# A graph block on one core: the aggregates' first half issued behind the convolution's last product, and its low part behind the convolution's

**Trace summary.** One profiled execution on the slowest core, in us unless ns is written; L12 is line 12 of the kernel. 1 busy time (PEld: TensorE's weight loads), 2 busy tenths in 40 slices (PEclk: granted clock), 3 DMA queues, 4 the chain that ended last, 5 costly groups with the idle time before them and its releaser, 6 DMA issues.

```text
span 327.2 us, 5822 instructions
## 1 busy us (share of the span) xinstructions
PE 293.0 (90%) x2025; PEld 267.5 (82%) x2025; DVE 256.3 (78%) x615; ACT 181.6 (55%) x332; POOL 21.3 (7%) x33
## 2 busy tenths in 40 slices
PE   5568666998999999999999999999999999999961
PEld 4468666788998899889988999889988998899860
DVE  5578988798989688968898598959896887764552
ACT  1495087698526854596529752885368554430430
POOL 6200100020002000200020000200020000000000
PEclk9599959999999999999999999999999999999995
DMA  7980019455039300941076204830192001001001
GB/s 185 255 180 2 0 43 219 127 134 124 2 74 192 116 9 5 231 120 33 2 167 139 81 2 103 174 111 0 50 207 69 0 26 41 3 0 49 18 10 54
DMA packets 28320, 27.45 MB, mean 84 GB/s; under 512 B 2532, under 2 KB 19956, under 8 KB 28164
## 3 DMA queue, kind: packets, MB, share of 16 engines
q1 hardware_dynamic: 27536, 26.75, 34.8%
q0 software_dynamic: 160, 0.07, 0.6%
q10 hardware_dynamic: 596, 0.27, 0.3%
HBM read 22.88 MB, written 4.19 MB: 83 GB/s over the span
## 4 chain that ended last, share of the span: by engine, by line
PE 75%; DVE 11%; issue 6%; ACT 4%; POOL 2%; DVEq 0%; POOLq 0%
PE bank L1022 20%; PE bank L1024 20%; PE bank L1023 20%; PE bank L1127 4%; PE bank L1098 4%; PE bank L1187 2%; DVE adj_T L723 2%; PE bank L1075 2%; PE bank L1117 1%; DVE edge_m L729 1%; DVE w_lo L820 1%; ACT w_hi L372 1%; PE bank L1108 1%; DVE place L827 1%; POOL rstd L333 1%
## 5 line engine op out<-in xcount | busy, mean ns | idle before, releaser
L1022 PE MATMUL bank<-a_hi,w_hi 128*128 128x248 f32 (+2 forms) x328 | 95.3, 290 | 4.6 <-DVE a_lo L669 2.6
L1023 PE MATMUL bank<-a_lo,w_hi 128*128 128x248 f32 (+2 forms) x328 | 92.0, 280 | 0.0
L1024 PE MATMUL bank<-a_hi,w_lo 128*128 128x248 f32 (+2 forms) x328 | 91.9, 280 | 0.0
L1022 PEld LDWEIGHTS bank<-a_hi,w_hi 128*128 128x128 f32 x328 | 62.9, 192 | 6.0 <-ACT w_hi L372 2.8
L1023 PEld LDWEIGHTS bank<-a_lo,w_hi 128*128 128x128 f32 x328 | 63.0, 192 | 0.6
L1024 PEld LDWEIGHTS bank<-a_hi,w_lo 128*128 128x128 f32 x328 | 62.8, 191 | 0.0
L333 POOL TENSOR_TENSOR rstd<-var_eps,halves 128x8 f32<-128x8 f32 (+1 forms) x9 | 13.6, 1512 | 215.5 <-DVE var_eps L635 215.5
L1022 PE MATMUL bank<-h_hi,w_hi 128*128 128x512 f32 (+1 forms) x66 | 27.3, 414 | 0.0
L1023 PE MATMUL bank<-h_lo,w_hi 128*128 128x512 f32 (+1 forms) x66 | 25.9, 393 | 0.0
L1024 PE MATMUL bank<-h_hi,w_lo 128*128 128x512 f32 (+1 forms) x66 | 25.9, 393 | 0.0
L454 ACT ACTIVATE nmp_hi<-bank 128x512 fp32r<-128x512 f32 x16 | 9.4, 596 | 28.7 <-PE bank L1127 28.7
(11 more groups left out here) (147 smaller groups left out, 651.0 us busy)
## 6 DMA issues: line engine op xcount, KB each, us to landing
adj_in<-in_adj SPq DMA_DIRECT2D x64, 256.0 KB, 6.1
place<-in_x SPq DMA_DIRECT2D x32, 64.0 KB, 2.2
out<-x_slot SPq DMA_DIRECT2D x32, 64.0 KB
out<-place SPq DMA_DIRECT2D x32, 64.0 KB
x_slot<-in_x SPq DMA_DIRECT2D x28, 64.0 KB, 2.4
place<-in_L_gnn_conv_w SPq DMA_DIRECT2D x1, 1088.0 KB, 8.2
place<-in_L_gnn_w_ih SPq DMA_DIRECT2D x1, 384.0 KB, 6.8
x_slot<-in_x ACTq DMA_DIRECT2D x4, 64.0 KB, 2.7
```

The lines of the kernel that those rows point to most:

```text
L1022: pe.matmul(out, w_hi[:, mat, :], hi, start=start, stop=False)
L1023: pe.matmul(out, w_hi[:, mat, :], lo, start=False, stop=False)
L1024: final = pe.matmul(out, w_lo[:, mat, :], hi, start=False, stop=stop)
```

**Starting point.**

| what | value |
|---|---|
| median of 3 executions | 327.71 us (326.63 to 328.28) |
| the profiled execution | 329.03 us |
| its span, first to last instruction | 327.2 us |
| TensorE matmul busy | 293.0 us, 90% of the span |
| VectorE busy | 256.3 us, 78% |
| ScalarE busy | 181.6 us, 55% |
| GpSimd busy | 21.3 us, 7% |
| DMA | 27.45 MB, mean 84 GB/s |
| mean granted TensorE clock | 0.963 |

**Reference program.**

```
h   = relu(layernorm(x))                                   # (64, 128, 128)
c1  = relu(bn1(conv1d(h.T, conv1_w)))                      # kernel of 1
xc  = relu(bn2(conv1d(c1, conv2_w, pad 8)) + h.T).T        # kernel of 17
s   = h @ w_se.T + b_se                                    # 3 columns
A   = exp(-|s_n - s_m|^2) * adj
x_nmp = A @ relu(h @ w_msg.T + b_msg)                      # the aggregates
gi  = concat(xc, x_nmp) @ w_ih.T + b_ih;  gh = h @ w_hh.T + b_hh
r, z = sigmoid(gi_r + gh_r), sigmoid(gi_z + gh_z)
out = x + (1 - z) * tanh(gi_n + r * gh_n) + z * h
```

**Change tried.** In `iteration` of TensorE, `aggregate(t, 0)` moves from between b0 and b1 to behind b1, directly ahead of `gru_products(s, 0)`. In `iteration` of VectorE, `nmp_low(t, 0)` moves from ahead of the two `conv_low` to behind them. ScalarE's list is as it was, and no instruction is added or taken away. Both edits act where `ahead` is true, in six iterations.

```
@@ VectorE, iteration(s)
                 conv_out(s, 1, 0)
                 conv_out(s, 1, 1)
-                if ahead:
-                    nmp_low(t, 0)
                 conv_low(s, 0)
                 conv_low(s, 1)
                 if ahead:
+                    nmp_low(t, 0)
                     a1_low_sums(t)
                     a1_low_phases(t)
                     nmp_low(t, 1)
@@ TensorE, iteration(s)
                 conv2_product(s, "b")
                 conv2_product(s, "b0")
+                conv2_product(s, "b1")
                 if ahead:
                     aggregate(t, 0)
-                conv2_product(s, "b1")
                 gru_products(s, 0, (lambda: aggregate(t, 1)) if ahead else None)
                 gru_products(s, 1)
```

**Predicted.** TensorE's list was taken to bound the steady pairs, with a stall for VectorE's masked edges in each. Saving 0.75 us in six pairs, 4.5 us, from the median 327.71 gave 323.2 us, range 322.1 to 325.3.

**Effect.** Run time went down by 1.5%.

| | before | changed |
|---|---|---|
| median, executions side by side | 327.61 us (326.63 to 328.28) | 322.58 us (322.24 to 323.35) |
| ratio, 95% interval | | 0.9852 (0.9821 to 0.9883) |
| the profiled execution, its span | 329.03, 327.2 | 322.24, 320.4 |
| one steady pair | 35.03 | 34.27 |

The change is faster by 1.5%. The forecast was 323.2 (322.1 to 325.3). Further down one of e3's six executions (327.52), and one of those of the kernel before beside e1 to e4, fell in a slower state of the chip and are left out. Of the file only the places of the calls changed; TensorE's lines are one lower in the rows of after (L1126 for L1127, and so on).

What follows compares the result with a forecast made beforehand.

Steps and rivals of the forecast that it cites:

- The bound: Steady pairs: TensorE's matmuls cover 34.52 of 35.03 us; the wait for VectorE's masked edges makes most of the 0.51 hole.
- The size: First aggregate on TensorE: costs 1.65 us stalled, 0.90 where it needn't wait, so 0.75 saved a pair, 4.5 in six.
- The lower end: Saving on TensorE bounded from below by the 0.52 us of idle time a pair, 3.1 us in six pairs.
- the whole step from 3.1 to 4.5 us: TensorE's saving: 3.1 us by idle time alone, 4.5 if a stall also leaves the weight load behind it bare.
- The cover: On TensorE, b1's 15 steps take 1.73 us and cover the wait for the masked edges with 1.04 to spare.
- The neighbours: ScalarE's and VectorE's later work shifts but keeps spare time; conv_high stays at 170.55 and TensorE's whole gain just passes.
- Only the idle time: Rival: the aggregate costs more behind b1, so only 0.52 us a pair, 3.1 in all, returns; 324.6 us; chance 0.12.
- Nothing moves: Rival: the aggregate waits for something moving with it, or VectorE's list keeps the pair at 35.03; 327.7 us; chance 0.06.
- ScalarE takes part of it back: Rival: ScalarE's list, tied to conv_out with spares 0.08 and 0.43, costs 0.45 us a pair; 325.0 us; chance 0.07.
- The slower rival: ScalarE's aggregate copy holds conv_high up 1.77 us, TensorE waits 1.13 for tr of half 0; 330.0 us; chance 0.03.
- The spare of tr of half 0: On ScalarE, tr of half 0 is done at 175.59 and TensorE wants it at 176.23: 0.64 us spare.
- half 1's as the tightest: On ScalarE, the list up to tr of half 1 ends at 180.54, wanted at 180.62: 0.08 us spare, 0.43 behind.

Runs made afterwards that it cites:

- e3: Against the kernel before: VectorE masks half 0's edges between its two adjacency transposes instead of behind both, TensorE's order unchanged; 323.07 us, ratio 0.9861.
- e1: Against the kernel before: only TensorE's edit, the first aggregate behind b1, VectorE's order unchanged; 322.47 us, ratio 0.9832.
- e4: Against the changed kernel: VectorE also masks half 0's edges between its two adjacency transposes; 322.94 us, ratio 0.9861 to the kernel before.
- p2: Against the changed kernel: first aggregate nine matmuls later, directly ahead of the second, ScalarE's list kept; 323.62 us, ratio 0.9855 to the kernel before.
- p3: Against the changed kernel: both aggregates ahead of half 0's convolution products, the first 18 matmuls later, ScalarE's list kept; 335.52 us, ratio 1.0204 to the kernel before.

**Why the prediction was right.**

**The bound.** TensorE's list set the pair, and its hole of 0.51 us was the one wait: after the move, busy time and length are the same 34.27.

**The size.** 0.75 us a pair was forecast and 0.76 measured (five periods: 175.23 before, 171.44 after). The lower end, 0.52 from the idle time alone, was the wrong way to read it: the timeline's idle time counts from a modelled end that lies 0.16 us behind the next possible start (0.27 us shown, 0.115 the step). That is 0.15 of the difference between 0.52 and 0.76. The rest is a longer aggregate: from its start to the next matmul's are 0.89 us where it was stalled (166.49 to 167.38) and 0.81 in the new place (164.17 to 164.98). The Trainium skill, "TensorE: Matmul & The Clock Gate", section "Step-by-step: what each phase is for", says that weight loads are pulled ahead of matmuls in flight. The trace agrees: in the changed kernel the load of the aggregate starts ahead of its matmul by 0.11 us, against 0.03. But the prediction put the whole step from 3.1 to 4.5 us down to that rule, and this is not borne out: 0.15 a pair is how ends are drawn, and whether the other 0.08 is the load can't be told from these runs. The 4.5 came from starts and did not need the rule.

**The cover.** b1 hid the wait; e4 shows that none of it was left.

**The neighbours.** ScalarE's `conv_high` didn't move, VectorE idled 0.30 for it, and in the sixth pair `conv_high` was held until 268.57, 1.17 us of idle time on VectorE, and TensorE had no wait for it, as forecast:

```profile
268.08 0.60 ACT L454 ACTIVATE nmp_hi<-bank 128x512 fp32r<-128x512 f32 x1 [5.57 <-PE bank L1126]
268.57 1.14 ACT L466 ACTIVATE conv_hi<-place 128x512 fp32r<-128x512 f32 x2
```

**The rivals.** "Only the idle time" falls with the period. "Nothing moves" falls with e1 and e3. "ScalarE takes part of it back" does not occur at this place, but p2 and p3 show it to be real further on: nothing at 6 matmuls behind, 0.04 to 0.09 us at 9, 2.11 at 18. The slower rival was priced as one copy that makes `conv_high` 1.77 us later; p3 is the same mechanism taken further, 2.75 later (5.87 behind the last b1 matmul, against 3.12), and slower than before by 2%. What I had off was the copy's step on ScalarE, 0.49 to 0.52 us instead of its shown duration of 0.60, and its start, 1.09 instead of 1.17 behind the aggregate's, so the cover was larger than stated; and in p2 the place of the first loss. The spare of tr of half 0, stated as 0.64, was 0.73 (it ends at 172.12 and is wanted at 172.85), and in p2 it is the first to give way, where the prediction had named half 1's as the tightest.

**The median.** 322.58 against 323.2: 0.6 under, less than the spread of executions, so what is confirmed closely is the 0.76 a pair and not the median. The changed profile's shorter start-up says nothing on the change.

**What to carry to other kernels.**

When one engine's list is full and a single recurring wait stands in it, put work that is ready, at least as long as the lateness, ahead of the waiting instruction; or let the other engine make the awaited half first, which here was worth the same. Read the price from starts of instructions, not from the idle column. Then look at who copies the moved result: in an in-order list the copy blocks what is queued behind it, and the number to know is how long that neighbour has to wait anyway.

**What the runs showed of the hardware.**

A matmul whose condition is met just when it could start, or later, takes a little more. In p2 tr ended 0.07 us ahead of the matmul that needed its bank; no wait is visible, but the step behind that start was 0.31 us instead of 0.2325, and the pair 0.04 to 0.09 us longer. Behind the two waits in p3 the steps were 0.35 and 0.34, and the stalled aggregate of before took 0.89 instead of 0.81. Why is not shown.

The same 0.08 us is seen behind each change from the aggregates' fp32 matmuls to a split product (164.98 to 165.29), with no wait there.

On TensorE the modelled end of a matmul lies about 0.16 us behind the next possible start (0.27 to 0.28 us drawn for 0.115, 0.40 for 0.2325), so that much of a wait is hidden: of p3's two, 0.27 us each by the starts, 0.10 is left between the drawn end and the next start (178.77 to 178.87), and neither stands in a row of waits.
